# Two-layer graph network on Trainium2: the last linear stage moved inside the second layer, block by block

## The chip, the cores and the metric

One core of a Trainium2 chip. The metric is the device time of one execution in microseconds, the median of three runs. Engines: TensorE (PE in the rows, its weight loads PEld), VectorE (DVE), ScalarE (ACT), GpSimd (POOL), SyncE (SP, which here only issues DMAs). A q behind a name (SPq) is the engine's own instruction queue.

## What is computed

12500 nodes of 128 floats, 400000 edges sorted by receiver (`dst`). Each of two layers normalises, aggregates over edges and adds to x:

```python
h = jnp.maximum(_layernorm(x, axis=-1), 0.0)
x = x + _L0_gnn_ref(h, edge_index, edge_weight, W, b)     # segment_sum(w * h[src]) @ W.T + b
h = jnp.maximum(_layernorm(x, axis=-1), 0.0)
x = x + _L1_gnn_ref(h, edge_attr_4, edge_attr_8, ...)     # below
...
s, v = up-projection of h                                  # becomes the table of the second layer
tpw = silu(silu(edge_feats @ A1 + b1) @ A2 + b2) @ A3      # four weights of 32 for each edge
mji = concat(ss*y_s*w0, (vs.y_v)/R3*w3, ss*y_v*w1, vs*y_s*w2)
message = jax.ops.segment_sum(mji, receiver, num_segments=num_nodes) / 10.0
out = message @ W_out (scalar and vector parts) / sqrt(64)
```

## The kernel before

The nodes stand in 98 blocks of 128. `arena` holds x (later buffers of the second layer), `agg` the sums, transposed (features on partitions, nodes along the row; the second layer has two planes of them). The edges form 3125 tiles of 128. Five tiles are an item (625 of them), five items a body (125), five bodies a macro (M = 25). An item's edges fall into a window of 64 nodes that starts at `base_i[item]`; `block_i[item]` is the last block of 128 that no later item touches.

Head: SyncE loads x in parts, VectorE takes mean and variance of 14 groups of seven blocks, ScalarE normalises them into the upper half of `agg`, SyncE stores them to `h0_table`. Before these stores its queue holds the first edge loads and 43 small loads of weights. ScalarE's queue issues the whole of `dst` (`d1`), the bounds of the items and W0 before its first activation. After the normalisation VectorE votes (lines 647 to 668) on whether edges are sorted and windows fit, which gives `passes` (1 for these inputs). Once `h0_table` is stored (`table_ready`), VectorE clears the upper half of `agg` (L837), then makes plan and blocks; TensorE transposes the first edge data, ScalarE copies it and the first picks, and GpSimd begins.

Both layers run `walk_body` on each engine. GpSimd gathers 128 rows a tile by indirect DMA (L403) into `rows`, which holds five items; a gather waits for the picks of its item (`picks_ready`) and until the item five earlier has been used (`used`: `sums` in the first layer, `mixed` in the second).

First layer: TensorE multiplies rows with one-hot matrices, VectorE adds the sums to `agg`, and three times a body (`STEPS`, items 0, 2, 4) a step turns one finished block: linear layer, x1, normalisation, up-projection, stored to `x1_table` and `up_table` by SyncE. After the loop, static steps do the last blocks; then `table_ready` is raised again, and only after that SyncE loads the first edge features.

Second layer, an item: TensorE's order is hidden1, scatter(0), edge_weights, hidden2, [in the first body of a macro `turn`, the transposes of the next macro's edges, into `bank[7]`], scatter(1), edge_weights. ScalarE's is the next picks, scale_rows(0), silu of hidden2, scale_rows(1), silu of hidden1, [copy of the turned edges]. VectorE's is thirds(0), one-hot, dots(0), mix(0), thirds(1), add_sums (L725), dots(1), mix(1) (ends in L812). SyncE only loads edges, nine DMAs a macro (L274, L279), as soon as the previous macro's are turned.

Last stage, after the second layer: for 14 groups of 896 nodes ScalarE copies the two planes (L412), TensorE multiplies by `w_out` (L1067), VectorE adds x1 (L884), SyncE loads x1 and stores the output (L361 to L375).

Of the kernel before, what the change touches and what calls it, by code (L numbers as in the profile page):

```python
# [25 lines left out]
def build_gnn(nc, x, src, dst, ea4, ea8, ew, W0, b, Wus, Wuv, A1, b1, A2, b2, A3, Wos, Wov, out):  # L26
# [37 lines left out]
    with ExitStack() as ctx:  # L64
# [50 lines left out]
        falls = scratch[:, 0:1563].bitcast(bf16)[:, 0:C1 - 1]  # L115
# [20 lines left out]
        fin = arena[:, 0:4 * GW]  # L136
        fin_sums = rows[:, :, :].rearrange("p s d -> p (s d)")[:, 0:2 * GW]

        agg_planes = agg[:, :].rearrange("p (k n) -> p k n", k=2)
        HALVES = [(0, min(GW, 512)), (min(GW, 512), GW)]  # L140
        HALVES = [h for h in HALVES if h[1] > h[0]]
        NH = len(HALVES)
        blocks_in = lambda h: range(HALVES[h][0] // P, HALVES[h][1] // P)
        where = lambda g: (g * P // 512, g * P % 512)

# [8 lines left out]
        b_lin, b_turned, b_up = (bank[i][:, 0:P] for i in range(3))  # L154

# [3 lines left out]
        order_in = sem("order_in")  # L159
        w_t_in = sem("w_t_in")  # L160
# [21 lines left out]
        fin_out = sem("fin_out"); fin_stored = sem("fin_stored"); fin_saved = sem("fin_saved")  # L182
# [71 lines left out]
        def _(sp):  # L254
# [14 lines left out]
            def load_edges(L, prep, macro, ends=True, feats=True):  # L269

                after(sp, sp_turn, L.turned, L.rounds * prep + 1)
                if ends:
                    for to, of in edge_data[L.n]:
                        sp.dma_start(to, tiles(of)[ds(MT * macro, MT), :]).then_inc(L.meta_in, 16)  # L274
                if feats and L.n == 1:
                    items = ea8.rearrange("(i t b e) c -> i t b (e c)", b=16, e=8, t=G)
                    for q in range(PAIRS):
                        for k in range(2):
                            sp.dma_start(raw_ef[q:q + PAIRS * (IM - 1) + 1:PAIRS, :, k, :],  # L279
                                         items[ds(IM * macro, IM), min(2 * q + k, G - 1), :, :]).then_inc(L.ef_in, 16)  # L280

            def load_all_edges(L):

                with sp.Fori(0, passes) as p:
                    with sp.Fori(1, M) as macro:
                        load_edges(L, L.preps_before(p) + macro, macro)
                    load_edges(L, L.preps_before(p) + M, 0)
                    load_edges(L, L.preps_before(p) + PREPS, 0)
# [121 lines left out]
        def _(act):  # L410
# [105 lines left out]
            for L in layers:  # L516
                act.sem_inc(L.turned_out, 1)
                if L.n == 1:
                    act.sem_inc(L.mlp_out, 1)
# [575 lines left out]
```

## Time and profile before

| | us |
|---|---|
| median of 3 runs | 8051.51 (8051.39 to 8053.53) |
| profiled execution, device time | 8050.12 |
| its span | 8048.3 |
| TensorE busy | 5938.9 (74%) |
| VectorE busy | 4189.9 (52%) |
| ScalarE busy | 3337.8 (41%) |
| GpSimd busy | 5912.6 (73%) |

Times in rows are microseconds from the span's start, mean durations in groups are in ns. Of the chain that ended last, GpSimd's gathers hold 42% and "issue" 29%, the time in which an engine waited for nothing that the profile shows; between two gathers 0.30 us of it stands each time. A row's bracket gives the engine's idle time before it and what released it.

### The profile page before, as it was taken

The page shows a single profiled execution, that of the slowest core. Times are in us where ns is not written, and L with a number is a line of the kernel's source. Part 1 is how long each engine was busy: PE and PEld are TensorE (multiplying, and loading weights), DVE is VectorE, ACT ScalarE, POOL GpSimd, SP SyncE. Part 2 cuts the span into 40 slices and gives each one's busy share as a digit, 9 for nine tenths or more (in the row PEclk, how much of TensorE's full clock was granted, in tenths as well). Part 3 has the DMA queues.
Part 4 walks back from the last instruction along what each step waited for, and adds up shares of the span by engine and source line. Part 5 has one row for each costly group of instructions (what it writes and reads, how often), then busy time and mean ns, then how long its engine had stood idle before and what let it go on. Part 6 is the DMA issues. An engine that isn't in the chain of part 4 may idle for free.

```text
span 8048.3 us, 162972 instructions
## 1 busy us (share of the span) xinstructions
PE 5938.9 (74%) x30223; PEld 4973.2 (62%) x30223; DVE 4189.9 (52%) x14666; ACT 3337.8 (41%) x10632; POOL 5912.6 (73%) x6258
## 2 busy tenths in 40 slices
PE   3666666666666666666688888888888888888887
PEld 2555555555555555555567777777777777777776
DVE  5333333333333333333356666666666666666664
ACT  2111111111111111111166766766676676677665
POOL 4777777777777777777667777777777777777773
PEclk9999999999999999999999999999999999999999
DMA  4222222222222222222222222222222222222223
GB/s 108 66 66 68 66 66 67 66 66 66 67 66 66 67 66 66 66 67 66 64 59 63 58 58 58 63 58 58 63 58 58 58 63 58 58 63 58 58 58 96
DMA packets 442047, 520.40 MB, mean 65 GB/s; under 512 B 182637, under 2 KB 335745, under 8 KB 441776
## 3 DMA queue, kind: packets, MB, share of 16 engines
q0 software_dynamic: 200000, 410.00, 19.7%
q1 hardware_dynamic: 240228, 107.51, 4.8%
q10 hardware_dynamic: 1676, 1.67, 0.1%
q14 instruction: 137, 1.12, 0.0%
q8 instruction: 6, 0.10, 0.0%
HBM read 456.42 MB, written 62.30 MB: 64 GB/s over the span
## 4 chain that ended last, share of the span: by engine, by line
POOL 42%; issue 29%; PE 15%; ACT 5%; DMA 3%; POOLq 2%; ACTq 2%; DVE 1%; DVEq 0%; SPq 0%; PEldq 0%
POOL rows L403 42%; PE bank L1021 4%; ACT arena L412 3%; PE bank L937 3%; PE bank L948 2%; PE bank L931 2%; DMA rows<-up_table,picks 2%; ACT arena L486 1%; POOLq L228 1%; PE bank L912 1%; PE bank L924 1%; ACTq L412 1%; PE bank L1004 1%; DMA out_dram<-arena 1%; ACT agg L431 0%
## 5 line engine op out<-in xcount | busy, mean ns | idle before, releaser
L403 POOL DMA_INDIRECT rows<-h_table,picks x3125 | 2952.3, 945 | 1040.4 <-issue 946.6
L403 POOL DMA_INDIRECT rows<-up_table,picks x3125 | 2948.9, 944 | 998.9 <-issue 918.9
L1004 PE MATMUL bank<-hot,rows 128*128 128x64 f32 x6250 | 1462.6, 421 | 871.6 <-DMA rows<-h_table,picks 856.3
L1004 PEld LDWEIGHTS bank<-hot,rows 128*128 128x128 f32 x6250 | 1385.8, 330 | 971.4 <-issue 916.5
L1021 PEld LDWEIGHTS bank<-hot,scratch 128*128 128x128 f32 x12500 | 1624.2, 198 | 303.3 <-DVE scratch L812 170.8
L412 ACT ACTIVATE arena<-rows,arena 128x128 f32<-128x128 f32 x6250 | 1784.8, 362 | 54.2 <-issue 18.9
L1021 PE MATMUL bank<-hot,scratch 128*128 128x64 f32 x12500 | 1607.0, 277 | 104.4 <-DVE scratch L812 104.2
L948 PE MATMUL bank<-a_pair,scratch 128*128 128x256 f32 (+1 forms) x3756 | 985.0, 372 | 0.0
L798 DVE TENSOR_REDUCE arena<-arena 128x64 f32<-128x192 f32 x1250 | 533.7, 427 | 857.5 <-ACT arena L412 839.3
L749 DVE TENSOR_TENSOR scratch<-bank,arena 128x128 f32<-128x128 f32 x377 | 109.8, 291 | 1636.9 <-PE bank L961 1636.9
L412 ACT ACTIVATE picks<-src_t 128x5 int32 (+1 forms) x1260 | 256.8, 204 | 1697.8 <-DMA rows<-h_table,picks 1135.1
L735 DVE TENSOR_SCALAR hot<-iota_free,dst_t,w_edge 128x64 f32<-128x64 f32 x3130 | 791.4, 340 | 115.4 <-issue 74.8
L787 DVE TENSOR_TENSOR arena<-rows,bank 128x128 f32<-128x128 f32 x2500 | 682.2, 314 | 311.1 <-DMA rows<-up_table,picks 306.8
L809 DVE TENSOR_TENSOR scratch<-arena,bank 128x384 f32<-128x384 f32 x1250 | 804.8, 644 | 0.3 <-PE bank L948 0.3
L931 PE MATMUL bank<-arena,a_blocks 128*128 (+1 forms) x2016 | 555.1, 399 | 217.1 <-ACT scratch L495 211.3
L966 PE MATMUL bank<-w_up,scratch 128*128 128x128 f32 x756 | 289.6, 487 | 535.0 <-DVE scratch L742 535.0
L937 PE MATMUL bank<-arena,a_pair 128*128 (+1 forms) x1254 | 566.9, 535 | 130.3 <-ACT arena L486 108.1
L948 PEld LDWEIGHTS bank<-a_pair,scratch 128*128 128x128 f32 x3756 | 639.6, 198 | 36.1 <-issue 0.6
L510 ACT ACTIVATE deviations<-spread 128x1 f32<-128x1 f32 x377 | 76.4, 203 | 1345.5 <-DVE spread L757 1345.5
L486 ACT ACTIVATE arena<-bank,b_col 128x480 f32 (+1 forms) x504 | 557.0, 1105 | 180.1 <-PE bank L931 176.9
L966 PEld LDWEIGHTS bank<-w_up,scratch 128*128 128x128 f32 x756 | 189.3, 311 | 635.0 <-issue 634.4
L931 PEld LDWEIGHTS bank<-arena,a_blocks 128*128 128x128 f32 x2016 | 361.8, 200 | 292.8 <-issue 133.9
(112 smaller groups left out, 4721.6 us busy)
## 6 DMA issues: line engine op xcount, KB each, us to landing
rows<-h_table,picks POOLq DMA_INDIRECT x3125
rows<-up_table,picks POOLq DMA_INDIRECT x3125
up_table<-scratch SPq DMA_DIRECT2D x378, 64.0 KB
x_table<-scratch SPq DMA_DIRECT2D x377, 64.0 KB
arena<-in_edge_attr_dram SPq DMA_DIRECT2D x162, 100.0 KB
arena<-in_edge_attr_dram SPq DMA_DIRECT2D x27, 250.0 KB
h_table<-agg SPq DMA_DIRECT2D x14, 448.0 KB, 6.2
arena<-x_table SPq DMA_DIRECT2D x14, 448.0 KB, 3.9
```

Source lines behind the costliest of these rows:

```text
L403: pool.indirect_dma_start(out=rows[:, s, :], out_offset=None, in_=L.table[:, :], in_offset=bass.IndirectOffsetOnAxis(ap=picks[:, s:s + 1], ...
L412: return nc.scalar.activation(to, of, ACT.Copy, **k)
L486: nc.scalar.activation(hid1[:, ds((n % 2) * BODY * PAIRS, BODY * PAIRS), :].rearrange("p q (b e) -> p e b q", e=NE8) [:, 2 * r:2 * r + 2], ...
L735: last = v.tensor_scalar(hot[:, THIRD[j], t, :], iota_free[:, :], dst_t[:, ds(col + t, 1)], w_edge[:, ds(col + t, 1)], ALU.is_equal, ALU.mult)
L787: last = v.tensor_tensor(scaled[g][:, :, :, 5 + i, :].rearrange("p c k u -> p k c u"), rows[:, G * j + a:G * j + z, :].rearrange("p k (c u ...
L798: v.tensor_reduce(scaled[g][:, 0, :, 4, :], scaled[g][:, 1, :, 5:8, :].rearrange("p k i u -> p k u i"), axis=AX.X, op=ALU.add).then_inc(L. ...
L809: v.tensor_tensor(msg[g][:, :, 1:4, :], four[:, :, 1:4, :], wts[:, 0].unsqueeze(2).to_broadcast([P, 2 * (z - a), 3, MUL]), ALU.mult)
L931: last = mm(b_mlp[:, 16 * BODY * PAIRS * i:16 * BODY * PAIRS * (i + 1)], a1_blocks[:, 2 * r + i, :], ef_t[:, :, ds((n % (2 * CH)) * BODY * ...
L937: mm(b_mlp[:, 0:PAIRS * P].rearrange("p (q e) -> p q e", q=PAIRS), a2_pair[:, :], hid1[:, ds((n % 2) * BODY * PAIRS + PAIRS * j, PAIRS), : ...
L948: last = mm(to[:, :, 64 * (2 * q - a):64 * (2 * q - a + k)], hid2[:, THIRD[j], q, :], a3_pair[:, :].rearrange("p (h x) -> p h x", h=2)[:, ...
L1004: last = mm(b_sums[j][:, 0:W], rows[:, G * j + t, :], hot[:, third, t, :], start=t == 0, stop=t == G - 1)
L1021: last = mm(b_sums[j][:, W * half:W * (half + 1)], msg[g][:, 2 * k + half, :, :].rearrange("p c u -> p (c u)"), hot[:, third, a + k, :], s ...
```

## The change

Five edits.

1. The last stage becomes a step in the second layer, three times a body (items 0, 2, 4): `stage_last` (ScalarE, a register load and a copy of the block's two planes, 128x256), `last_linear` (TensorE, two matmuls into `b_fin`, a part of `bank[7]`), `add_x1` (VectorE, behind mix(1)), `move_out` (SyncE: load of the x1 block into `fx`, wait for the add, store of `fo`). `fx`, `fo` and the sums each have one buffer. Two blocks remain after the layer.
2. The votes stand after the eighth group of the normalisation; the comparison of neighbours is a subtraction on GpSimd.
3. The loads of the bounds and of W0 go to GpSimd's queue.
4. In the first layer plan, first transposes, picks and blocks come ahead of the wait for `table_ready`; the clearing of `agg` and the setup of `w_out` come behind it. For the second layer the last picks of the first are used.
5. One static block between the layers instead of two, and the first edge features are loaded between its stores. SyncE walks the second layer with the code of the first.

```diff
+            def move_out(t, at):
+                sp.dma_start(fx, x1_table[ds(at, P), :]).then_inc(fin_x, 16)
+                after(sp, sp_turn, fin_out, t + 1)
+                sp.dma_start(out[ds(at, P), :], fo).then_inc(fin_stored, 16)
...
+            def walk(L):
...
+                    with sp.Fori(0, M - 2) as m:
+                        store_body(L, p, m, 0)
+                        load_edges(L, L.preps_before(p) + m + 2, m + 2)
+                        with sp.Fori(1, CH) as c:
+                            store_body(L, p, m, c)
...
             load_edges(layers[1], 0, 0, feats=False)
-            store_x1(done, LAST * P)
-            store_up(done, sp.value_load(block_i[0:1, NIT:NIT + 1], min_val=0, max_val=NODES - 2 * P))
-            store_x1(done + 1, (LAST + 1) * P)
-            store_up(done + 1, LAST * P)
-            store_up(done + 2, (LAST + 1) * P)
+            load_feats(layers[1], 0, 0, 3)
+            store_up(done, LAST * P)
+            store_x1(done, (LAST + 1) * P)
+            load_feats(layers[1], 0, 3, 4)
+            store_up(done + 1, (LAST + 1) * P)
+            load_feats(layers[1], 0, 4, 6)
...
             sp.sem_inc(table_ready, 1)
-            load_edges(layers[1], 0, 0, ends=False)
-            load_all_edges(layers[1])
+            walk(layers[1])
...
+            pool.wait_ge(order_in, 16)
+            nc.gpsimd.tensor_tensor(falls, d1[:, 0:C1 - 1], d1[:, 1:C1], ALU.subtract).then_inc(fallen, 1)
...
+            def stage_last(t, at, to=fin_sums):
+                after(act, act_turn, fin_ready, t)
+                copy(to.rearrange("p (k n) -> p k n", k=2), agg_planes[:, :, ds(at, P)]).then_inc(fin_staged, 1)
...
                                 scale_rows(L, p, n, j, 0)
+                                if j in STEPS:
+                                    seq = n * BODY + j
+                                    t = (p * NBODY + n) * NST + STEPS.index(j)
+                                    after(act, act_turn, L.added, p * (NIT + 1) + seq + 1)
+                                    at = act.value_load(block_i[0:1, ds(seq, 1)], min_val=0, max_val=NODES - 2 * P)
+                                    stage_last(t, at)
...
+            def add_x1(t, sums, x1, to, loads, stores):
+                after(dve, dve_turn, fin_x, 16 * (loads + 1))
+                after(dve, dve_turn, fin_stored, 16 * stores)
+                dve.wait_ge(fin_ready, t + 1)
+                v.scalar_tensor_tensor(out=to, in0=sums, scalar=INV_OUT, in1=x1, op0=ALU.mult, op1=ALU.add
+                                       ).then_inc(fin_out, 1)
...
                     mix(1)
+                    if j in STEPS:
+                        t = (p * NBODY + n) * NST + STEPS.index(j)
+                        add_x1(t, b_fin, fx, fo, t, t)
...
+            def last_linear(t, to=b_fin, sums=fin_sums, staged=1):
+                after(pe, pe_turn, fin_staged, t + staged)
+                after(pe, pe_turn, fin_out, t)
+                for k in range(2):
+                    last = mm(to, sums[:, P * k:P * (k + 1)], w_out[:, k, :], start=k == 0, stop=k == 1)
+                last.then_inc(fin_ready, 1)
```

SyncE in the second layer, before: the edge loads of one macro. `raw_ends` and `arena` are the edge buffers; 25x16x64 is one of the six feature loads.

```order
L228 ISA
L274 DMA raw_ends<-in_src_dram 125x128 [waits turned_1]
L274 DMA raw_ends<-in_dst_dram 125x128
L274 DMA arena<-in_edge_attr_dram 125x512
L279 DMA arena<-in_edge_attr_dram 25x16x64 x6
```

SyncE now, at the end of a macro's first body: `scratch<-x_table` is the load of an x1 block into `fx`, `out_dram<-arena` the store of `fo`.

```order
L314 DMA out_dram<-arena 128x128 [waits fin_out]
L227 ISA
L280 DMA raw_ends<-in_src_dram 125x128 [waits turned_1]
L280 DMA raw_ends<-in_dst_dram 125x128
L280 DMA arena<-in_edge_attr_dram 125x512
L273 DMA arena<-in_edge_attr_dram 25x16x64 x6
L340 UNCONDITIONAL_BRANCH
L340 ISA
L321 TENSOR_LOAD block_i
L321 ISA x2
L312 ISA
L312 DMA scratch<-x_table 128x128
```

The nine loads stand between the store of one step and the x1 load of the next, in one queue.

TensorE in the second layer, item 2 of a macro's first body, before: hidden2 (384 columns), a round of transposes, scatter(1).

```order
L937 MATMUL bank<-arena,a_pair 128x384
L228 REGISTER_ALU
L228 REGISTER_ALU [waits turned_out_1,floats_1]
L912 MATMUL bank<-ident,arena 128x75 [waits ef_in_1]
L912 MATMUL bank<-ident,arena 128x75 x3
L1018 REGISTER_ALU
L1021 MATMUL bank<-hot,scratch 128x64 [waits mixed_1]
L1021 MATMUL bank<-hot,scratch 128x64 x5
```

TensorE now, at a place of the same kind (item 2, with the round into the same bank):

```order
L962 MATMUL bank<-arena,a_pair 128x384
L227 REGISTER_ALU [waits fin_out]
L937 MATMUL bank<-ident,arena 128x75 [waits turned_out_1,floats_1]
L937 MATMUL bank<-ident,arena 128x75 x3
L227 REGISTER_ALU
L227 REGISTER_ALU [waits turned_out_1]
L998 MATMUL bank<-w_out,scratch 128x128 [waits fin_staged,fin_out]
L998 MATMUL bank<-w_out,scratch 128x128
L1052 REGISTER_ALU
L1055 MATMUL bank<-hot,scratch 128x64 [waits mixed_1]
```

Two matmuls, and a wait for ScalarE's copy of the turned edges, stand ahead of scatter(1).

VectorE at the head, before: the clearing of `agg` waits for the table, and the plan comes behind it.

```order
L826 MEMSET scratch 128x128 [waits chain]
L828 MEMSET flag 128x1 [waits chain]
L837 MEMSET agg 128x12544 [waits chain,agg_zeroed,table_ready]
L838 UNCONDITIONAL_BRANCH
L838 ISA
```

VectorE now, from the same memsets on; the clearing follows behind the blocks.

```order
L858 MEMSET scratch 128x128 [waits chain]
L860 MEMSET flag 128x1 [waits chain]
L867 UNCONDITIONAL_BRANCH [waits chain,agg_zeroed]
L867 ISA
L694 TENSOR_SCALAR base_i<-base_f,flag 1x651 [waits plan_next_0,turned_0]
L695 TENSOR_SCALAR base_neg<-base_f,flag 1x651
L227 REGISTER_ALU [waits turned_0]
L732 CAST ends_f<-raw_ends 125x256 [waits meta_in_0]
...
L877 MEMSET agg 128x12544 [waits plan_step_0,table_ready]
```

Plan, transposes, first one-hots and blocks moved ahead of the wait for the table.

## Rows read from the trace of the kernel before

**Rows 1.** Stages: length; busy PE, PEld, DVE, ACT, POOL (xcount); TensorE clock, DMA share, GB/s
```profile
100.40:4004.90 3904.50, 2425.83 (x9058) 2022.58 (x9058) 1505.42 (x6767) 554.21 (x2195) 2952.26 (x3125) 1.00 0.25 66
...
4107.00:7952.60 3845.60, 3376.57 (x20417) 2834.12 (x20415) 2568.08 (x7473) 2672.92 (x8165) 2906.31 (x3080) 0.96 0.23 59
```

**Rows 2.** Timeline of the head: start, duration, engine, line, operation [idle before]
```profile
55.92 19.67 SPq L301 DMA_DIRECT2D h_table<-agg  x14
...
60.25 5.48 ACT L431 ACTIVATE agg<-arena,scales 128x128 f32<-128x128 f32 x14
...
60.69 3.41 DVE L647 TENSOR_TENSOR scratch<-rows 128x3124 bf16<-128x3124 int32 x1
...
82.81 10.51 DVE L837 MEMSET agg<- 128x12544 f32 x1 [6.39 <-issue]
...
100.45 1.14 POOL L403 DMA_INDIRECT rows<-h_table,picks  x1 [88.27 <-ACT picks L412]
```

**Rows 3.** Timeline between the layers and into the second layer's first macro
```profile
4014.15 0.31 ACT L412 ACTIVATE scratch<-agg 128x128 f32<-128x128 f32 x1 [0.53 <-DVEq L857]
...
4019.35 0.30 ACT L412 ACTIVATE scratch<-agg 128x128 f32<-128x128 f32 x1
...
4035.07 0.94 POOL L403 DMA_INDIRECT rows<-up_table,picks  x1 [30.24 <-ACT picks L412]
...
4039.25 1.96 PE L912 MATMUL bank<-ident,arena 75*128 75x75 f32 x8 [3.60 <-DMA arena<-in_edge_attr_dram]
...
4071.89 0.94 POOL L403 DMA_INDIRECT rows<-up_table,picks  x1 [5.91 <-DVE scratch L812]
```

**Rows 4.** Timeline of the end: the last add of sums, the last issue
```profile
7961.24 0.29 DVE L725 TENSOR_TENSOR agg<-bank,agg 128x128 f32 x1 [1.86 <-PE bank L1021]
...
8045.32 0.52 SPq L375 DMA_DIRECT2D out_dram<-arena  x1
```

**Rows 5.** VectorE's add of sums, one an item, in a macro's start
```profile
4219.61 0.29 DVE L725 TENSOR_TENSOR agg<-bank,agg 128x128 f32 x1 [0.25 <-issue]
...
4259.81 0.29 DVE L725 TENSOR_TENSOR agg<-bank,agg 128x128 f32 x1 [0.23 <-issue]
...
4270.12 0.29 DVE L725 TENSOR_TENSOR agg<-bank,agg 128x128 f32 x1
...
4295.07 0.29 DVE L725 TENSOR_TENSOR agg<-bank,agg 128x128 f32 x1
```

**Rows 6.** End of an item's mixing, and the gather five items later
```profile
4266.61 0.35 DVE L812 TENSOR_TENSOR scratch<-arena,bank 128x192 f32<-128x192 f32 x1
...
4276.33 0.95 POOL L403 DMA_INDIRECT rows<-up_table,picks  x1 [0.31 <-issue]
```

**Rows 7.** SyncE's queue: first and last of a macro's edge loads
```profile
4255.26 0.28 SPq L274 DMA_DIRECT2D raw_ends<-in_src_dram  x1
...
4256.63 9.00 SPq L279 DMA_DIRECT2D arena<-in_edge_attr_dram  x6
```

**Rows 8.** Single operations that are nearest to the new ones
```profile
98.17 0.34 SPq L274 DMA_DIRECT2D raw_w<-in_edge_weight_dram  x1
...
102.15 0.29 DVE L712 CAST ends_f<-raw_ends 125x256 f32<-125x256 int32 x1 [1.83 <-DMA raw_w<-in_edge_weight_dram]
...
4007.57 0.31 ACT L412 ACTIVATE scratch<-agg 128x128 f32 x1 [0.82 <-issue]
...
8038.64 3.39 PE L1067 MATMUL bank<-w_out,rows 128*128 128x128 f32 x28 [0.64 <-DVE arena L884]
```

**Rows 9.** Macro's start: scatter(1), ScalarE's copies of turned edges, hidden2
```profile
4226.19 2.67 PE L1021 MATMUL bank<-hot,scratch 128*128 128x64 f32 x12
4226.60 0.61 ACT L412 ACTIVATE arena<-bank 128x125 f32 x3 [2.24 <-PE bank L924]
...
4255.21 0.42 ACT L412 ACTIVATE arena<-bank 128x300 f32 x1 [2.42 <-PE bank L912]
...
4262.43 0.81 PE L937 MATMUL bank<-arena,a_pair 128*128 x2
```

## What the change does to the time

> **What bounds the kernel now.** Read first the busy time of each engine by stage [rows 1]. In the first layer GpSimd issues 3125 gathers, nothing else is near full, and 3904.5 us / 3125 is 1.249 us a gather. In the second layer, from 4107 on, it is 3845.6 / 3080 = 1.249 us again, TensorE is busy 88% of the time beside it. So both layers run at GpSimd's pace: an item (five tiles) costs 6.24 us, a body (five items) 31.2, a macro (five bodies) 156.1. Only three pieces lie outside: the head until the first gather at 100.4 us [rows 2], the stand between the layers of 30.2 us [rows 3], and the last stage, 86.8 us from the last sum to the end [rows 4]. The change works on all three, and it pays with work put into the second layer.
>
> What the second layer can take is not the 12% of TensorE that is free, but what the pipeline does when rows lie ready. The starts of VectorE's add of the sums, one an item, show it [rows 5]. After the start of a macro five items take 4259.81 - 4219.61 = 40.2 us (six rounds of transposes go between them); five later ones, not waiting for rows, take 4295.07 - 4270.12 = 24.95. A macro needs 40.2 + 4 x 24.95 = **140.0 us against GpSimd's 156.1**: 16 us of headroom, for 15 new steps. A second limit is depth: rows hold five items, and a gather may start when the item five earlier is mixed. At the worst place, the second item of the second body, mixing ends at 4266.96 and the gather that needs it starts at 4276.33 [rows 6]: 9.4 us to spare.
>
> **Last stage, removed.** After the add of 7961.24 (0.29 us) there stay two blocks instead of 14 groups: two copies of ScalarE (0.8 us), two matmuls (14 take 3.39 us [rows 8], so 0.48), VectorE 0.35, two stores at 0.4 with their waits, and the 2.5 us that passed from the last issue's end (8045.84) to the end of the span [rows 4]. That is 5.5 us: end at 7967, **-81.3**, bounds -79 to -83.
>
> **Head.** The votes, from 60.7 on, leave the end of the normalisation. But the gathers wait for table_ready, and the table's stores are issued from 55.9 to 75.6, after 43 small loads in the same queue [rows 2]; these loads stay. VectorE gets some 9 us more inside the normalisation; its end, 65.7, may move a microsecond or two, which the stores, later anyhow, don't see. So table_ready stays just ahead of 82.8. What goes is behind it: 10.51 us of clearing, plan, blocks, transposes and picks, until 100.45 [rows 2]. All of that is now ahead of the wait, or (the clearing) beside the gathers: the first item's rows need 6.2 us of gathers plus landing, its add comes 2 us after the clearing, and four more items fit into the buffers. First gather at about 83.4: **-17**, bounds -12 (loads on GpSimd's own queue or the subtraction of 3124 columns there late) and -21.
>
> **Between the layers.** One of two static steps goes: a step takes 4019.35 - 4014.15 = 5.2 us [rows 3]. The feature loads start before the table is ready, so the transposes do not wait for them until 4039.25; that chain comes 7.9 us earlier. GpSimd starts about 10 us earlier since its first picks stand, but its sixth item still waits for the first item's mixing, as at 4071.89 (idle 5.91 us) [rows 3]. So the gain is the chain's: **-8**, bounds -5 and -10.
>
> **The step inside the second layer**, 375 times: ScalarE loads a register and copies 128x256, TensorE does two matmuls between hidden2 and scatter(1), VectorE adds x1 at the item's end, SyncE loads a block, waits for that add, stores. None of it costs anything while 140.0 plus the additions stays under 156.1 and the worst place under 9.4. The additions:
> - TensorE: 0.48 us a step [rows 8]. With rows ready TensorE hardly stands, so it counts in full on two of a body's steps. On the third (item 4, without hidden1) mixing ends last, and ScalarE's part counts. Nearest rows: a copy of 128x128 is 0.31 after 0.82 of issue for a register load and two waits [rows 8]; ScalarE's engine is busy just ahead here and hides some: 0.4, bounds 0 and 0.95. A body: 2 x 0.48 + 0.4 = 1.4, four bodies **5.6**, bounds 3 and 9.
> - First body: the new matmuls use the transposes' PSUM bank and wait for ScalarE's copy out of it. scatter(1) went at 4226.19, the copy ended at 4227.21 [rows 9]: +1.0, +0.5 matmuls, +0.5 for what then runs slower; item 2 +1.0, the next body's item 0 +0.5. **3.5**, bounds 2 and 6.
> - **SyncE's queue.** This one is not in the diff's words. Before, SyncE had nothing to do in this layer but the edge loads. They took from 4255.26 to 4265.63, 10.4 us for nine issues [rows 7], and nobody waited. Now they stand, in order, between the store of the first body's last step and the x1 load of the next body's first. That last step: copy out ends 4255.63 [rows 9], matmuls and add until 4256.5, store until 4257.1, block of loads until 4267.5, register load 0.6, x1 block from issue to landing 3.4 (the load at 98.17 was waited for until 102.15, 4.0 us, behind two others [rows 8]; lower bound 2.0): 4271.5. VectorE could have added at 4262.43 + 0.81 + 0.48 = 4263.7 [rows 9]. It stands 7.8 us at the end of that item, with all of the next items' work queued behind, and TensorE then waits for mixing and runs its next matmuls slower, 1 us. **8.8**, bounds 5.5 and 11.
>
> Sum: 140.0 + 5.6 + 3.5 + 8.8 = 157.9, 1.8 us over GpSimd's 156.1; at the worst place 3.5 + 7.8 = 11.3 against 9.4, 1.9 over. Either way GpSimd loses about 2.0 us a macro, 24 x 2.0 = 48. In the first macro the buffers are at their limit from the start (the wait of 5.91 us), so all 11.3 count: 59 together. Forecast: 8050.1 (the profiled execution; span 8048.3) - 81.3 - 17 - 8 + 59 = 8003; the median shown is 1.4 higher: **8005 us**, -0.6%.
>
> **Rivals.**
> (A) The block of loads stays covered: landing at its lower bound and ScalarE's part hidden give 140 + 3 + 2 + 5.5 = 150.5 and 7.5 < 9.4. Only the first macro pays, some 7: 8052 - 106 + 7 = 7953. For it: slack in every row is generous on average; against it: four bounds low at once.
> (B) Slower than before: the second layer becomes bound by its own chain of TensorE, ScalarE and VectorE. Every microsecond a macro over 156.1 costs 25; the gain of 106 is used up, with 0.2% on top, from 122 of loss, 4.6 us a macro, a need of 160.7. At the upper bounds 140 + 9 + 6 + 11 = 166 the loss is 9.9 x 24 + 17 = 255 and the time 8200; at 162, 8100. For it: TensorE is full when rows are ready. Against: it needs two of three terms near their top.
> (C) In between, a loss of 4.6 down to 3.3 us a macro: within 0.2%.
> (D) As forecast, but GpSimd cannot issue while VectorE clears 128x12544 in 10.51 us [rows 2]; no gather lies beside that fill in the trace of before. The head's gain is then 6.5: 8016. The Trainium skill, SBUF — State Buffer, section "SBUF: two separate sides", has a VectorE operation in a two-port mode lock GpSimd out of writing descriptors for the whole instruction. Whether this fill is one no row shows.
>
> **Chances.** Forecast (7980 to 8035) 0.36; D 0.08; A and what lies up to 7980, 0.22; C 0.13; B 0.21. The measurement tells about 0.2% (16 us) from no change: faster 0.66, same 0.13, slower 0.21. The range 7946 to 8090 holds A, the forecast, C and the nearer half of B, and leaves out some 0.15.
>
> **What would show it.** Right: in the profile after, the first gather at 83 to 85, the second layer's near 4005 to 4010, the end 5 to 6 us after the last add; in the second layer, once in 156 to 160 us, VectorE waits 7 to 9 us for the landing of the x1 block, right behind nine edge loads on SyncE's queue, and GpSimd idles about 2 us for VectorE shortly after. If GpSimd never idles beyond 0.3 us there, A is right. If VectorE and GpSimd wait in every body, not once a macro, or the five-item spacing with rows ready is over 28 us, B is. If GpSimd pauses around 83 to 94, D. Wrong altogether would be a table_ready that moved, or picks that are not ready by then.

## Result and profile after

| | before | after |
|---|---|---|
| median, us | 8052.52 (8051.39 to 8054.35, 4 runs) | 8232.17 (8211.98 to 8245.17, 4 runs) |
| ratio | | 1.0221, 95% interval 1.0199 to 1.0242 |
| profiled execution (span), us | 8050.12 (8048.3) | 8211.98 (8209.9) |

The changed kernel is 2.2% **slower**; the forecast was 8005, 0.6% faster, and the time lies above the range. The profiled execution is the fastest of the four, so the rows can account for the 161.6 us between the two spans, where the medians are 179.7 apart. One execution of a later kernel, the profiled one of e5_best, was disturbed (12470 us, its four others within 5 us of each other) and is left out. All cuts are at GpSimd's gathers and VectorE's add of the sums.

Gathers of the changed kernel (timeline of GpSimd: start, duration, engine, line, operation [idle before]): the first ones, the last of the first layer, the first of the second.

```profile
81.45 1.22 POOL L404 DMA_INDIRECT rows<-h_table,picks  x1 [52.62 <-ACT picks L413]
82.98 0.98 POOL L404 DMA_INDIRECT rows<-h_table,picks  x1 [0.30 <-issue]
...
4010.27 0.95 POOL L404 DMA_INDIRECT rows<-h_table,picks  x1 [0.30 <-issue]
4034.68 0.95 POOL L404 DMA_INDIRECT rows<-up_table,picks  x1 [23.46 <-issue]
```

The last gather of the first layer in the kernel before, for the same cut:

```profile
4003.89 0.94 POOL L403 DMA_INDIRECT rows<-h_table,picks  x1 [0.30 <-issue]
```

The last add of the changed kernel, and SyncE's last issue (timelines of the end):

```profile
8205.26 0.29 DVE L746 TENSOR_TENSOR agg<-bank,agg 128x128 f32 x1 [1.65 <-PE bank L1055]
...
8208.09 0.40 SPq L367 DMA_DIRECT2D out_dram<-zeros  x1
```

| piece | before | after | change | forecast |
|---|---|---|---|---|
| head, to the first gather | 100.45 | 81.45 | -19.0 | -17 |
| 3125 gathers of the first layer | 3903.4 | 3928.8 | +25.4 | 0 |
| last gather to first of the second layer | 31.2 | 24.4 | -6.8 | -8 |
| second layer, to the last add of sums | 3926.2 | 4170.6 | +244.4 | +59 |
| from there to the end | 87.1 | 4.6 | -82.4 | -81.3 |
| sum | | | +161.6 | -47 |

Three terms of five hold within 2 us. The other two missed by 25 and by 185 us.

**The second layer.** Add of the sums, one an item, at the starts of one macro's five bodies and of the next macro (of 26 such rows; [rows 5] answer to them):

```profile
4235.75 0.29 DVE L746 TENSOR_TENSOR agg<-bank,agg 128x128 f32 x1 [0.35 <-issue]
...
4281.64 0.29 DVE L746 TENSOR_TENSOR agg<-bank,agg 128x128 f32 x1 [0.33 <-issue]
4296.23 0.29 DVE L746 TENSOR_TENSOR agg<-bank,agg 128x128 f32 x1 [0.17 <-issue]
...
4318.77 0.29 DVE L746 TENSOR_TENSOR agg<-bank,agg 128x128 f32 x1 [0.33 <-issue]
...
4344.98 0.29 DVE L746 TENSOR_TENSOR agg<-bank,agg 128x128 f32 x1 [0.34 <-issue]
...
4371.18 0.29 DVE L746 TENSOR_TENSOR agg<-bank,agg 128x128 f32 x1 [0.33 <-issue]
...
4399.13 0.29 DVE L746 TENSOR_TENSOR agg<-bank,agg 128x128 f32 x1 [0.34 <-issue]
```

The bodies take 45.9, 37.1, 26.2, 26.2 and 27.95 us, 163.4 in all. The mean macro is 165.4 us (4070.56 for the first of the 626 adds, 8205.26 for the last, 25 macros); it was 155.7 before (4069.48 to 7961.24). On the mean of the 25 macros the bodies take 46.8, 38.4, 26.2, 26.2 and 27.8 us; before, the first took 40.6. The third and fourth bodies are an item's chain with rows ready and a step in three of five: 26.2 against 24.95, the +1.25 a body that was forecast as +1.4. The last body's extra 1.75 us is no work of the step. In its last item ScalarE waits for gathered rows to land (timeline of ScalarE, then the view of the waits; it does so at this place in 24 of the 25 macros):

```profile
4394.42 0.21 ACT L413 ACTIVATE picks<-src_t 128x5 int32 x1 [2.23 <-DMA rows<-up_table,picks]
```

```profile
ACT picks L413 <- DMA rows<-up_table,picks: 51.8, 28, 2.2
```

The second body is 10.9 longer than the third, nearly all of it in its first item (14.6 us, 4281.64 to 4296.23). SyncE's queue and VectorE beside it:

```profile
4278.38 0.35 SPq L314 DMA_DIRECT2D out_dram<-arena  x1
4279.12 0.34 SPq L280 DMA_DIRECT2D raw_ends<-in_src_dram  x1
...
4280.49 8.76 SPq L273 DMA_DIRECT2D arena<-in_edge_attr_dram  x6
4290.55 0.38 SPq L312 DMA_DIRECT2D scratch<-x_table  x1
```

```profile
4277.94 0.29 DVE L791 SCALAR_TENSOR_TENSOR arena<-bank,scratch 128x128 f32<-128x128 f32 x1 [2.12 <-PE bank L998]
...
4293.51 0.29 DVE L791 SCALAR_TENSOR_TENSOR arena<-bank,scratch 128x128 f32<-128x128 f32 x1 [10.26 <-DMA scratch<-x_table]
```

That is the stall the forecast named, at the place it named: the x1 block is loaded behind nine edge loads, and VectorE stands 10.26 us for it. GpSimd, with its five items of rows full, stands behind VectorE; that is where it loses time, and at the macro's end the same five items have run out, so that the chain waits for GpSimd too. The views of the waits (engine, what, line <- releaser: us in total, times, longest) show VectorE's stall once a macro, GpSimd's waits for VectorE's mixing, and TensorE behind ScalarE three times a macro:

```profile
DVE arena L791 <- DMA scratch<-x_table: 266.0, 25, 11.9
...
POOL rows L404 <- DVE scratch L841: 287.7, 173, 9.5
...
PE bank L998 <- ACT arena L413: 93.5, 76, 1.4
```

The second row was 42.8 us before. The third is the step's matmul (L998) in a first body, waiting for ScalarE's copy of turned edges out of the bank they share. What comes behind one of them, on TensorE (item 2 of a first body, changed kernel):

```profile
4424.99 0.68 PE L998 MATMUL bank<-w_out,scratch 128*128 128x128 f32 x4 [1.16 <-ACT arena L413]
4425.51 2.21 PE L1055 MATMUL bank<-hot,scratch 128*128 128x64 f32 x12
4427.52 1.59 PE L973 MATMUL bank<-a_pair,scratch 128*128 128x256 f32 x4
4428.90 1.81 PE L956 MATMUL bank<-arena,a_blocks 128*128 x4
```

and at the same place one macro earlier:

```profile
4262.66 0.68 PE L998 MATMUL bank<-w_out,scratch 128*128 128x128 f32 x4 [1.17 <-ACT arena L413]
4263.18 1.45 PE L1055 MATMUL bank<-hot,scratch 128*128 128x64 f32 x12
4264.47 0.87 PE L973 MATMUL bank<-a_pair,scratch 128*128 128x256 f32 x4
```

In the first the twelve scatter matmuls take 2.21 us and not 1.45, the weights 1.59 and not 0.87: TensorE runs them, and what follows until about 4432.9, at the lower of its two levels, 1.2 GHz in place of 2.4. The stages of that stretch (length, busy PE, granted clock, DMA share, GB/s) say so:

```profile
4418.00:4424.00 6.00, 4.51 (x27) 1.00 0.20 55
4425.00:4432.00 7.00, 7.00 (x32) 0.57 0.24 66
```

In the second the stand is as long, 1.17 us, and the matmuls behind it run at full speed. The low stretch behind item 2 is as long as in the first cut in 3 of the 25 macros (their first bodies take 49.5 us), shorter in 6, and missing in 16 (first bodies 45.9 to 47.4 us). So a wait costs its 1.2 us always, and the slower matmuls only now and then; what all of it is worth, e2_bank below shows. By the stages (length; busy PE, PEld, DVE, ACT, POOL; TensorE clock, DMA share, GB/s), the second layer's granted clock is 0.92, where [rows 1] has 0.96:

```profile
4107.00:8196.00 4089.00, 3602.58 (x21920) 3081.69 (x21920) 2583.77 (x7853) 2750.75 (x8546) 2933.55 (x3084) 0.92 0.26 68
```

**The gathers** themselves are longer, in both layers; this no step of the forecast had. The profile page's groups (busy, mean ns | idle before), changed kernel, where the kernel before has means of 944 and 945:

```profile
L404 POOL DMA_INDIRECT rows<-up_table,picks x3125 | 2973.2, 951 | 1211.5 <-issue 915.3
L404 POOL DMA_INDIRECT rows<-h_table,picks x3125 | 2977.3, 953 | 1005.1 <-issue 951.0
```

From 81.45 to 4010.27 there are 3124 spacings of 1.2576 us; before, from 100.45 to 4003.89, they were 1.2495.

### The profile page after: what moved, and what is told of

The parts are those of the page before. It is cut to its first block, busy times and chain, and to the rows that moved or that the text cites. A ratio compares the mean times of both kernels' runs of the same rounds, so it can differ in the third digit from the quotient of the medians.

```text
span 8209.9 us, 176128 instructions
## 1 busy us (share of the span) xinstructions
PE 6110.9 (74%) x31332; PEld 5168.5 (63%) x31332; DVE 4202.8 (51%) x15014; ACT 3388.1 (41%) x10972; POOL 5970.0 (73%) x6263
## 4 chain that ended last, share of the span: by engine, by line
POOL 33%; PE 30%; issue 24%; SPq 4%; ACT 3%; DVE 3%; DMA 2%; POOLq 1%; DVEq 1%; ACTq 1%
POOL rows L404 33%; PE bank L1055 11%; PE bank L973 6%; PE bank L962 5%; PE bank L956 3%; SPq L273 3%; PE bank L998 2%; ACT arena L413 2%; PE bank L937 1%; POOLq L227 1%; PE bank L949 1%; DMA scratch<-x_table 1%; ACT arena L479 1%; ACTq L413 0%; DVE arena L827 0%
## 5 line engine op out<-in xcount | busy, mean ns | idle before, releaser
L1055 PEld LDWEIGHTS bank<-hot,scratch 128*128 128x128 f32 x12500 | 1646.5, 203 | 380.3 <-DVE scratch L841 302.5
L1055 PE MATMUL bank<-hot,scratch 128*128 128x64 f32 x12500 | 1649.4, 282 | 252.1 <-DVE scratch L841 204.8
L973 PE MATMUL bank<-a_pair,scratch 128*128 128x256 f32 (+1 forms) x3756 | 1016.4, 382 | 0.0
L973 PEld LDWEIGHTS bank<-a_pair,scratch 128*128 128x128 f32 x3756 | 660.3, 204 | 40.9 <-issue 0.6
L791 DVE SCALAR_TENSOR_TENSOR arena<-bank,scratch 128x128 f32<-128x128 f32 x376 | 109.6, 292 | 899.0 <-PE bank L998 633.0
```

Source lines behind the costliest of these rows:

```text
L973: last = mm(to[:, :, 64 * (2 * q - a):64 * (2 * q - a + k)], hid2[:, THIRD[j], q, :], a3_pair[:, :].rearrange("p (h x) -> p h x", h=2)[:, ...
L1055: last = mm(b_sums[j][:, W * half:W * (half + 1)], msg[g][:, 2 * k + half, :, :].rearrange("p c u -> p (c u)"), hot[:, third, a + k, :], s ...
```

## Experiments

A measured time is a median, and its ratio is to runs of the kernel before on the same chip (8049 to 8054 us).

**e1_prefetch: SyncE's order.** The block for the next step is loaded behind the store of this one. Beside what is shown there is a first load ahead of the loop, and the counts that VectorE waits for go up by one.

```
 def move_out(t, at, to_come):
-    sp.dma_start(fx, x1_table[ds(at, P), :]).then_inc(fin_x, 16)
     after(sp, sp_turn, fin_out, t + 1)
     sp.dma_start(out[ds(at, P), :], fo).then_inc(fin_stored, 16)
+    sp.dma_start(fx, x1_table[ds(to_come, P), :]).then_inc(fin_x, 16)
 ...
```

> Only SyncE's order changes: the x1 block of the next step is loaded right behind the store of the step before it, so in the second body of a macro it is under way ahead of the nine edge loads. In the changed kernel a macro of the second layer takes 167.0 us: 51.2 for the first body, 37.1 for the second, 26.2 for each other. Theory (SyncE's queue costs the second body 10.9 us): second body 26.2, VectorE's wait for x_table in 24 places gone, need per macro 51.2 + 4 x 26.2 = 156, so GpSimd's gathers (125 x 1.2575 = 157.2) set the pace again or nearly: 25 x (167.0 - 157.2) = 245 us less, about 7985 us, and 0.992 of the kernel before. Rival (depth of the rows): the first body alone, 51.2 us, is longer than what GpSimd can run ahead, so it stops GpSimd even if the sum of a macro would fit: macro about 160 us, total about 8055. Rival (the loads from DRAM are slow, not late): the wait stays where it is, total above 8200.

Measured: 8007.36 us (7997.65 to 8016.55), ratio 0.9951 (0.9935 to 0.9968). 225 us go with that one load moved. SyncE's queue, then the views of the waits (GpSimd's for VectorE, VectorE's for x1):

```profile
4269.74 0.35 SPq L313 DMA_DIRECT2D out_dram<-arena  x1
4270.27 0.35 SPq L314 DMA_DIRECT2D scratch<-x_table  x1
...
4272.37 8.91 SPq L273 DMA_DIRECT2D arena<-in_edge_attr_dram  x6
4283.43 0.39 SPq L313 DMA_DIRECT2D out_dram<-arena  x1
```

```profile
POOL rows L408 <- DVE scratch L845: 70.7, 154, 8.1
...
DVE arena L795 <- DMA scratch<-x_table: 36.0, 14, 3.6
```

The nine loads are as slow as ever, now in front of a store that nobody waits for. The wait for x1 falls from 266 to 36 us, GpSimd's for VectorE from 288 to 71. Between the two profiled executions the mean macro falls from 165.4 to 156.9, and 25 x 8.5 = 213 are all but 1 of the 214 us between their spans. The median is 22 us above the 7985 expected, which took 167.0 us of one macro for the mean; with 165.4 it would have been 8232 - 25 x 8.2 = 8027, 20 us too high.

**e2_bank: the step's bank.**

```
-b_fin, b_last = bank[7][:, 3 * P:4 * P], bank[0][:, 0:P]
+b_fin, b_last = bank[0][:, 3 * P:4 * P], bank[7][:, 0:P]
 ...
 if j in STEPS:
-    if first:
-        after(pe, pe_turn, L.turned_out, ...)
     last_linear(...)
```

and, in `turn()`, the transposes' wait for `fin_out` is taken out.

> The step's matmuls write bank 0 instead of bank 7, where the transposes go, and the waits between the two (three a macro for ScalarE's copies out of bank 7, and the transposes' wait for VectorE) go with it; SyncE's queue is as in the changed kernel. Theory (each of the three waits costs itself, 1.2 to 1.4 us, and the low TensorE clock behind it, together some 7 us a macro over the estimate of 3.5): first body 51.2 -> 44 us, macro 167 -> 160, total about 8212 - 7 x 25 = 8037 if the place of the wait for the x1 block does not give it back; TensorE's granted clock in the second layer rises from 0.92 towards the 0.96 of before. Rival (the three steps themselves stretch the first body, the waits only show it): first body 49 us or more, macro 165 or more, total above 8160.

Measured: 8107.57 us (8099.42 to 8113.73), ratio 1.0075 (1.0058 to 1.0091): 125 us less than the changed kernel, 5 a macro and not the 7 expected (8037), but well under the rival's 8160. Between the profiled executions the mean macro falls from 165.4 to 160.9 and its first body from 46.8 to 42.8. The waits themselves were 93.5 us, 3.7 a macro of these 4.5; the second layer's granted clock goes from 0.92 to 0.93 only. The stall behind the edge loads is still there (242.0 us in 25).

**e8_wait_kept: bank or wait.** Only the first of e2's edits, all waits left in.

```
-b_fin, b_last = bank[7][:, 3 * P:4 * P], bank[0][:, 0:P]
+b_fin, b_last = bank[0][:, 3 * P:4 * P], bank[7][:, 0:P]
```

> The changed kernel with b_fin in bank 0 in place of bank 7, and all its waits left in: TensorE still waits for ScalarE's copies out of bank 7 three times a macro, though nothing needs it. It parts the two halves of e2_bank, which took 125 us. Theory (the waits cost the time, not the bank): within 15 us of the changed kernel's 8232, first body of the second layer 46.5 us. Rival (writing to the bank that ScalarE reads or VectorE adds from is what costs): as e2_bank, about 8108 us, first body 42.8 us.

Measured: 8237.04 us (8227.79 to 8247.30), as the changed kernel. TensorE's wait for ScalarE is unchanged, 93.5 us in 76. It is the waits, and not the sharing of a bank, that cost the 125 us.

**e3_both: e1 and e2 together.**

> Both edits together. Theory (two separate terms, which add): need per macro 44 + 4 x 26.2 = 149 us, under the 157.2 of GpSimd's gathers, so GpSimd never stops in the second layer for longer than 0.3 us but for the start of a layer; total 8212 - 25 x 9.8 = 7967 us, 0.990 of the kernel before. If the depth of the rows bites at the first body, e3 is 10 us or more faster than e1_prefetch; if not, the two are the same within 5 us. Rival (a third term, steps in the other bodies, is enough to hold GpSimd up): total above 8010.

Measured: 7994.69 us (7993.24 to 7995.13), ratio 0.9931 (0.9915 to 0.9948). The two savings, 225 and 125, do not add: 237.5 together, since GpSimd's own pace is the floor. It is 12.7 us better than e1_prefetch alone by the medians, but only 2.5 by the profiled executions, and in the trace of e1_prefetch GpSimd stands in the first two macros alone. So a first body that holds GpSimd up in e1_prefetch is possible in its other executions (up to 8016.55), and not shown. The 7967 expected took 167.0 us for the mean macro as well; with 165.4 it would have been 8007.

**e4_loads: the small loads back on ScalarE's queue**, in the changed kernel.

```
 @block.gpsimd
-pool.dma_start(small_i...); pool.dma_start(raw_bounds...) x2; pool.dma_start(w_t[:, :], W0)
 @block.scalar
 act.dma_start(d1, ...)
+act.dma_start(small_i...); act.dma_start(raw_bounds...) x2; act.dma_start(w_t[:, :], W0)
```

> The four small loads of the head go back from GpSimd's queue to ScalarE's, nothing else. In the first layer the changed kernel takes 3929.8 us for 3125 gathers, 1.2575 us each, where the kernel before took 3904.5, 1.249 each. Theory (the loads on GpSimd's queue leave something behind that makes each later gather on that queue 8 ns longer): gathers at 1.249 again, first layer 26 us shorter, total about 8206 against the changed kernel's 8232, first gather at 81 to 84 us. Rival (addresses or the engines' other work in the first layer make the gathers longer): still 1.2575 each, total within 10 us of the changed kernel.

Measured: 8205.60 us (8191.43 to 8211.47), 27 less, as expected. The gathers are back at 944 and 945 ns:

```profile
L397 POOL DMA_INDIRECT rows<-up_table,picks x3125 | 2948.8, 944 | 1256.8 <-issue 886.8
L397 POOL DMA_INDIRECT rows<-h_table,picks x3125 | 2952.6, 945 | 1009.0 <-issue 1006.8
```

**e5_best: e1, e2 and e4 together**, and **e10_best_again**, the same kernel once more, for its trace.

> Three edits on the changed kernel: the x1 block loaded ahead, the step's sums in bank 0, and the four small loads on ScalarE's queue. e3_both stands at 7994.69 us with 3125 gathers a layer at 1.2575 us, and GpSimd sets the pace of both layers there. Theory (GpSimd's pace is the bound of both layers, and the loads on its queue cost each gather 8 ns): 2 x 3125 x 0.008 = 50 us less, about 7944 us, 0.987 of the kernel before; macro of the second layer 156.1 us. Rival (with faster gathers the second layer's own chain is next, first body 44.2 us and the depth of the rows): macro stays at 157.0, only the first layer gains, about 7969 us.

> The same kernel as e5_best, whose profiled execution was a disturbed one, for its trace. By the theory behind e5_best: about 7948 us, gathers 1.2495 us apart in the first layer, the macro of the second layer 156.1 us, first gather at 80 to 82 us, GpSimd stopped in the second layer only at its start. Against it would be gathers at 1.2575, or bodies in which GpSimd waits for VectorE.

Measured: e5_best 7948.76 us (7946.43 to 7950.62), ratio 0.9873 (0.9857 to 0.9890), with 7944 expected; e10_best_again 7946.06. This is 1.3% under the kernel before and 3.4% under the changed one. Timelines of e10_best_again, GpSimd and then VectorE:

```profile
80.27 1.14 POOL L401 DMA_INDIRECT rows<-h_table,picks  x1 [56.68 <-issue]
...
3982.86 0.96 POOL L401 DMA_INDIRECT rows<-h_table,picks  x1 [0.30 <-issue]
4007.79 0.94 POOL L401 DMA_INDIRECT rows<-up_table,picks  x1 [23.97 <-issue]
```

```profile
7938.01 0.29 DVE L750 TENSOR_TENSOR agg<-bank,agg 128x128 f32 x1 [1.65 <-PE bank L1057]
```

Head -20.2, first layer's gathers -0.8, between the layers -6.3, second layer 3930.2 (+4.1), end 6.3 in place of 87.1 (-80.8): -104 on the span of before. So 375 steps fit into the second layer for 4 us, when nothing makes an engine wait in the wrong place; GpSimd stands in the first macro alone. That is the picture of rival A and its time (7953), but only after three edits.

**What makes the gathers longer.** Ten kernels ask it, all but the first two with one execution each. e6_before_loads is the kernel before with its four small loads on GpSimd's queue (three of them with a semaphore of their own). e7_w0 is e3_both with the weight's load alone on ScalarE's queue, the other three still on GpSimd's. A gather's time below is the mean of the first layer's.

> The kernel before with one edit: its four small loads go from ScalarE's queue to GpSimd's, as in the changed kernel. Both its layers run at GpSimd's pace. Theory (the loads on GpSimd's queue make each gather behind them 8 ns longer): gathers 1.2575 us apart in both layers in place of 1.2495, 6250 x 0.008 = 50 us more, about 8100 us. Rival (the longer gathers of the changed kernel come from something else that the loads only go along with, as the votes or the clearing beside the gathers): within 5 us of 8049.

> e3_both with one of the four small loads, the 128x128 weight, on ScalarE's queue; the three strided loads of single numbers stay on GpSimd's. The profile of the changed kernel counts 128 packets more than 200000 on the queue of the gathers, which is as many as this load has rows. Theory (that load shifts what the gathers put into their queue): gathers at 1.2495 us, about 7944 us. Rival (any load there does it, or the strided ones do): 1.2575 us, about 7995 us.

Measured: e6 8060.14 us (8056.89 to 8062.28), ratio 1.0011 (1.0002 to 1.0021), gathers of 947 ns (946 in the second layer): 10 us and not the 50 expected, nor the rival's nothing. e7 7998.03 us, 952 ns: the weight's load is not needed for the effect. The loads alone do a fifth of it. Next the place in the instruction stream, with one-column clearings put ahead of GpSimd's loops, four as here in e9_pad4 (on e5_best) and e11_loads_pad4 (on e3_both), twelve in e12_loads_pad12:

```
+for k in range(4):
+    nc.gpsimd.memset(rows[:, SLOTS - 1, P - 1 - k:P - k], 0.0).then_inc(consts, 1)
+pool.wait_ge(consts, 7)
 pool.wait_ge(passes_ready, 1)
```

> e5_best (small loads on ScalarE's queue) with four clearings of one column each put on GpSimd ahead of its loops. It asks what made the gathers 1.2575 us apart in the changed kernel: e6_before_loads, with the same loads on GpSimd's queue, has them at 1.2515. Theory (where GpSimd's loop stands behind the instructions ahead of it matters, not the loads as such): a pitch that differs from e5_best's 1.2495 by 2 ns or more, total 7955 to 8000. Rival (only DMAs on that queue matter): 1.2495, total about 7948.

> e3_both (small loads on GpSimd's queue, pitch 1.2575) with the same four clearings. Theory of the place in the code: another pitch than 1.2575, down to 1.2495, total 7945 to 7990. Rival (the loads as such): 1.2575 and about 7995.

> The same with twelve clearings. Theory of the place: a third pitch between 1.2495 and 1.2575 or one of the two, total between 7945 and 7995. Rival (the loads as such): 1.2575, about 7995.

Measured: 7948.76, 7997.90 and 7996.53 us, gathers of 945, 953 and 953 ns. The clearings change nothing, in either case; the theory of the place falls. What the changed kernel has beside the loads, and e6 has not, is the subtraction of 3124 columns on GpSimd. e13 adds it to e6:

```
 @block.gpsimd
+pool.wait_ge(order_in, 16)
+nc.gpsimd.tensor_tensor(agg[:, NODES - (C1 - 1):NODES].bitcast(i32), d1[:, 0:C1 - 1], d1[:, 1:C1],
+                        ALU.subtract).then_inc(fallen, 1)
+pool.wait_ge(fallen, 1)
 nc.gpsimd.memset(agg_all[:, 0:P + NODES], 0.0).then_inc(agg_zeroed, 1)
```

> e6_before_loads with the subtraction of 3124 columns on GpSimd as in the changed kernel (its result is not used). e6_before_loads lost 10 us, gathers 1.2515 us apart; the changed kernel has 1.2576. Theory (loads on GpSimd's queue and the subtraction behind them act together): 1.2575, about 8098 us. Rival (the subtraction has no part): 1.2515, about 8060 us.

Measured: 8099.52 us, 45 over the kernel before beside it; 953 ns. In e5_best, which has the subtraction, one load or two go back to GpSimd's queue:

> e5_best (7948.76 us, pitch 1.2495) with one of the four loads back on GpSimd's queue, the 127 strided single numbers. Theory (any strided load on that queue does it): pitch 1.2575, about 7996 us. Rival (each load brings its share, by its descriptors): 1.250 to 1.251, 7950 to 7955 us.

> e5_best with two of the four loads back on GpSimd's queue, each of 625 strided single numbers into one partition. Theory (any strided load does it): 1.2575, about 7996. Rival (the share by descriptors, of which these have most): 1.256 to 1.2575, 7988 to 7996.

> e5_best with one of the four loads back on GpSimd's queue, the 128x128 weight. e7_w0 had the other three there and 1.2572. Theory (any load there does it): 1.2575, about 7996 us. Rival (only the strided ones): 1.2495, about 7948 us.

Measured: 7995.79, 7993.63 and 7991.22 us, gathers of 953, 953 and 952 ns. One load (e14, e16) or two (e15) cost nearly all of it, whichever they are. Last, the order: e17 is e16 with the load behind the subtraction.

```
-pool.dma_start(w_t[:, :], W0).then_inc(w_t_in, 16)
 ...
 nc.gpsimd.tensor_tensor(falls, d1[:, 0:C1 - 1], d1[:, 1:C1], ALU.subtract).then_inc(fallen, 1)
+pool.dma_start(w_t[:, :], W0).then_inc(w_t_in, 16)
```

> e16_w0 (7991 us, pitch 1.2569) with the weight's load issued behind the subtraction on GpSimd in place of ahead of it. Theory (it is the order: what the subtraction does to the engine after a load of this kind): gathers at 1.2495 us, about 7948 us, or a third value as in e6_before_loads, 1.2515. Rival (both on the engine, in any order): 1.257, about 7991 us.

Measured: 7947.35 us. The same two instructions, in the other order, and 44 us less. The head of GpSimd's timeline and the profile page's group in e16_w0, then the same two in e17_load_behind:

```profile
1.32 0.71 POOL L377 DMA_DIRECT2D w_t<-in_L_gnn_W_dram  x1 [0.82 <-POOLq L1115]
...
7.96 5.39 POOL L385 TENSOR_TENSOR agg<-rows 128x3124 int32<-128x3124 int32 x1 [5.11 <-DMA rows<-in_dst_dram]
```

```profile
L402 POOL DMA_INDIRECT rows<-h_table,picks x3125 | 2975.5, 952 | 1008.1 <-issue 1007.8
```

```profile
7.83 5.39 POOL L384 TENSOR_TENSOR agg<-rows 128x3124 int32<-128x3124 int32 x1 [6.25 <-DMA rows<-in_dst_dram]
13.16 0.74 POOL L385 DMA_DIRECT2D w_t<-in_L_gnn_W_dram  x1
```

```profile
L402 POOL DMA_INDIRECT rows<-h_table,picks x3125 | 2951.6, 945 | 1008.6 <-issue 1000.6
```

Why a load ahead of the subtraction leaves 6250 later gathers 8 ns longer, and the same load behind it does not, stays open.

## Why the prediction was wrong

**Right:**
- The head (-19.0 for -17): the votes are out of the way, and what is left to wait for is the table. By the trace's semaphore events SyncE raises `table_ready` at 79.9 us (80.1 before); the picks, which the row of 81.45 names, hold GpSimd less than 0.5 us more. The forecast had read 82.8 for the table from the row of the old fill, hence the 2 us.
- The end: -82.4 for -81.3; it comes 4.6 us after the last add's start, forecast 5.8 (0.29 and 5.5).
- Between the layers: -6.8 for -8.
- The place and the kind of the new stall, once a macro, behind nine edge loads on SyncE's queue.
- The price of a step in a body with rows ready: 1.25 us for 1.4.
- Rival D fell: the fill lies beside gathers of 0.95 us, 0.30 apart, as everywhere (timeline of VectorE, then of GpSimd, changed kernel):

```profile
87.72 10.51 DVE L877 MEMSET agg<- 128x12544 f32 x1 [2.79 <-issue]
```

```profile
88.06 0.95 POOL L404 DMA_INDIRECT rows<-h_table,picks  x1 [0.30 <-issue]
...
93.09 0.95 POOL L404 DMA_INDIRECT rows<-h_table,picks  x1 [0.31 <-issue]
```

What the Trainium skill, SBUF — State Buffer, section "SBUF: two separate sides", says of operations in a two-port mode did not show beside this one; measured, a fill of 10.51 us held no gather up.

**Wrong: the sum of the second layer's need per macro.** It was 157.9; measured are 163.4 in the macro shown and 165.4 on the mean. The terms, on the means of the 25 macros:
- The first body, 3.5 with a top of 6, measured 6.3 (46.8 against 40.6). The waits were foreseen, at three places, 1 us each. With the slower matmuls behind them they had 3.0; e2_bank takes 4.0 off the first body. The larger miss is what e2_bank leaves there: 42.8 against 40.6, 2.2 us of steps without those waits, for the 0.5 that the forecast gave their matmuls.
- SyncE's queue, 8.8 with a top of 11, measured 12.2 (38.4 against 26.2; 10.9 in the macro shown), of which e1_prefetch takes 11.3. The x1 block came when forecast (in the macro shown 14.8 us from the end of the store's issue, 4278.73 to 4293.51; the forecast had 14.4). But VectorE was ready for it 5.3 us after the step before it (4277.94, and 4293.51 - 10.26), where the step "VectorE could have added at 4263.7" had 7.2.
- The steps in the other four bodies came out 0.6 lower (5.0 for 5.6).
- The last body's 1.6 (27.8 against 26.2) is the wait for rows. The text held the two limits, the sum against GpSimd's pace and the depth of five items, for two ways to the same 2.0; measured, both bite in one macro, GpSimd standing in the second body and the chain at the end of the fifth.

2.8 + 3.4 - 0.6 + 1.6, and 0.3 for a first body of 40.6 and not 40.2 in the kernel before, are the 7.5 between 157.9 and 165.4.

Seven microseconds in 158 would be a fair estimate anywhere else. Here the sum stood 1.8 us above the point where the loss begins, and every microsecond above it costs 25: so a loss of about 2.0 a macro became 9.7 (155.7 to 165.4), and 59 became 244. Rival B had this slope (a need of 166 for 8200; 165.4 was measured) and was given 0.21. Its condition, "two of three terms near their top", was more than met: both lie above their tops. Its signs were not: VectorE's wait for x1 and GpSimd's stand come once a macro and not in every body, and five items with rows ready take 26.2 us and not over 28. So the mechanism was the forecast's and the size was B's. The ends of the sum were 150.5 and 166, on both sides of 156.1; the text took the middle of all three terms at once and ended its range at 8090, where its own upper end gave 8200.

**Wrong: the gathers.** The loads on GpSimd's queue were weighed only as a delay of the head (the lower bound of that term). That a GpSimd DMA ahead of a GpSimd subtraction makes each of the 6250 gathers behind longer was in no row of before, and is 25 us in the first layer. In the second layer it is hidden in the changed kernel, which waits there for other things, and comes back once these are mended: e3_both to e5_best, 46 us. Why it happens stays open.

## What to carry to other kernels

Before adding waits to an engine, write down the whole queue of the engine that issues the loads, and issue the load that somebody waits for ahead of the block that nobody waits for: one load moved was 225 us here. When a sum lands within a few per cent of the pace of the bounding engine, the forecast is its slope, not its middle: give both sides, and look for the terms that push over the edge (here the cost of new steps in the body that was already the longest). A wait put ahead of a matmul only because two things share a PSUM bank can be had for nothing with a bank that is idle at that moment: three waits of 1.2 us a macro were 125 us here.

## What the runs showed of the hardware

- A DMA of GpSimd's queue followed by a 128x3124 int32 subtraction on GpSimd makes all later gathers 952 or 953 ns long and not 945 (pitch 1.2576 for 1.2495 us), 44 to 49 us here (e16_w0 against e17_load_behind, e11_loads_pad4 against e9_pad4); the same two in the other order, or the subtraction without a DMA, do not; DMAs without the subtraction do 2 ns (e6_before_loads).
- Behind a stand of TensorE of 1.16 us the granted clock fell to the lower level for several microseconds (twelve matmuls 2.21 us for 1.45, four 1.59 for 0.87); behind one of 1.17 us at the same place a macro earlier it did not. In 25 macros it fell there 9 times.
- VectorE's row of a fill can start after the fill can. For 128x12544 the row begins at 82.81 in the kernel before, where `table_ready` came at 80.1, and in the changed kernel 2.79 us after the row ahead of it, with nothing shown to wait for. Read from the row's start, the table seemed 2.7 us later than it was.
- A gather's row in the profile ends before its data is there. The Trainium skill, Perfetto Trace Analysis, section "DMA Instruction — SWDGE (GPSIMD)", has such a row end with the last descriptor written and not with the data. The trace agrees: the first five gathers' rows end at 87.76 us, and ScalarE waits for their landing until 89.56:

```profile
89.56 0.21 ACT L413 ACTIVATE picks<-src_t 128x5 int32 x1 [8.84 <-DMA rows<-h_table,picks]
```

- Six edge loads of 25x16x64 elements on SyncE's queue take 8.8 us to issue, 1.46 each, and the load or store of a dense 128x128 block 0.35 to 0.38: a queue's issue time is a cost of its own, even where no byte is late.
